# Gathering a quarter of the destination offsets while the third table is built, and computing the spline weights after that table

### What is the reference?

```python
edge_index = jnp.stack([src, dst])
h = jnp.maximum(_layernorm(x, axis=-1), 0.0)
x = x + _L0_gnn_ref(h, edge_weight, edge_attr_3, edge_index, ...)   # radial network times spherical harmonics, summed by dst
h = jnp.maximum(_layernorm(x, axis=-1), 0.0)
x = x + _L1_gnn_ref(h, edge_index, edge_attr_3, ...)
...
# in _L1_gnn_ref: row, col = src, dst
h = jax.nn.elu(h @ stn3_w + stn3_b)
t = h @ stn4_w + stn4_b                                   # (3125, 3)
new_pseudo = jnp.clip(pseudo + t[col] - t[row], 0.0, 1.0)
basis2, idx2 = spline_basis(new_pseudo)                   # 8 weights and 8 kernels of 5*5*5 for each edge
return spline_conv(x, row, col, basis2, idx2, conv_w, conv_b)
```

### What was edited?

The pass of layer 0 no longer gathers `t_tab` into the row buffers. Instead, GpSimd gathers six tiles behind each group's eight source gathers, straight into a free part of `basis` (612 tiles in all), and the other 204 during the third table's block. The addition of those offsets to `att3` leaves the group's message and is done once for all tiles, and it, the clamp and the spline weights stand in a block of their own between the table and the pass "e3".

```diff
+        t_dst = basis[:, TE * 5:TE * 8].rearrange("p (t k) -> p t k", k=3)
...
                                 gp.indirect_dma_start(rows[key][:, x, k, :], None, table, bass.IndirectOffsetOnAxis(
                                     ap=idx[:, here:here + 1], axis=0)).then_inc(s[f"{key}{x}"], 16)
+                        if "gp_more" in env:
+                            env["gp_more"](gp, g)
...
-        def table_block(name, F, z_tab, more_v=None):
+        def table_block(name, F, z_tab, more_v=None, more_gp=None):
...
+                if more_gp:
+                    @block.gpsimd
+                    def _(gp):
+                        more_gp(gp)
...
+        EARLY = 6
+        SPLIT = EARLY * (TE // G0)
+        t_early, t_late = sem("t_early"), sem("t_late")
+
+        def gather_t(gp, tiles, landed):
+
+            for t in tiles:
+                gp.indirect_dma_start(t_dst[:, t, :], None, t_tab, bass.IndirectOffsetOnAxis(ap=idx1d[:, t:t + 1], axis=0)
+                                      ).then_inc(landed, 16)
...
-                per = 7
+                per = 6
...
-                v.wait_ge(s[f"t{x}"], 16 * G * i + 16 * G)
-                done(v.tensor_tensor(a3, a3, env["rows"]["t"][:, x], ALU.add))
                 v.tensor_tensor(a3, a3, rows[:, :, 32:35], ALU.subtract)
...
-            env.update(sp=sp_prog, a_first=hidden, v_begin=v_begin, pe_first=radial, message=message)
-
-        edge_phase("e0", G0, 4, 6, (("h", h0_tab, idx1s[:, :], 1, C + 3), ("t", t_tab, idx1d[:, :], 1, 3)),
+            env.update(sp=sp_prog, a_first=hidden, v_begin=v_begin, pe_first=radial, message=message,
+                       gp_more=lambda gp, g: gather_t(gp, range(EARLY * g, EARLY * g + EARLY), t_early))
+
+        edge_phase("e0", G0, 4, 6, (("h", h0_tab, idx1s[:, :], 1, C + 3),),
                    32, dst_q, dst_r, layer0)
...
                 vec_norm(v)
-                v.tensor_scalar(att3, att3, 0.0, 1.0, ALU.max, ALU.min).then_inc(s["spline"], 1)
-                v.wait_ge(s["spline"], 1)
-                spline_weights(v, s["spline"], 1, att3, False, spline_tmp)
                 v.wait_ge(s["features"], 1)
                 copy_features(v, nodeT)
 
-        table_block("z3", 32, z3_tab)
+        table_block("z3", 32, z3_tab, more_gp=lambda gp: gather_t(gp, range(SPLIT, TE), t_late))
+
+
+        at[0] = 0
+        spline_tmp = (carve(EP, [TE, 3]), carve(EP, [TE, 3]), carve(EP, [TE, 3, 2]), carve(EP, [TE, 2, 2]), carve(EP, [TE]))
+        with nc.Block() as block:
+            moved = sem("n3_moved")
+
+            @block.vector
+            def _(v):
+                v.wait_ge(t_early, 16 * SPLIT)
+                v.wait_ge(t_late, 16 * (TE - SPLIT))
+                v.tensor_tensor(att3, att3, t_dst, ALU.add).then_inc(moved, 1)
+                v.wait_ge(moved, 1)
+                v.tensor_scalar(att3, att3, 0.0, 1.0, ALU.max, ALU.min).then_inc(moved, 1)
+                v.wait_ge(moved, 2)
+                spline_weights(v, moved, 2, att3, False, spline_tmp)
+
         local_phase("e3", 8, z3_tab, idxz, 7 * 64, 32, spline_conv)
```

More of the change, by code:

```diff
@@ L1435, in build @@
         wst = carve(128, [2, KN * 32], BF16)
-        spline_tmp = (carve(EP, [TE, 3]), carve(EP, [TE, 3]), carve(EP, [TE, 3, 2]), carve(EP, [TE, 2, 2]), carve(EP, [TE]))
         with nc.Block() as block:
             vec_norm, sca_norm = layer_norm(1)
-            s = {k: sem("n0_" + k) for k in ("sum", "turned", "features", "spline")}
+            s = {k: sem("n0_" + k) for k in ("sum", "turned", "features")}
             @block.sync
```

### Where does the old version spend its time?

How to read it: one execution, slowest core, us unless ns; L and a number is a source line. 1 busy time by engine, 2 the same in 40 slices (tenths; PEclk the granted TensorE clock), 3 DMA queues, 4 the chain that set the end, 5 groups by cost and what they waited for, 6 DMA issues and landing times. The chain is left out here.

```text
span 9458.0 us, 95018 instructions
## 1 busy us (share of the span) xinstructions
PE 4792.2 (51%) x22004; PEld 3037.4 (32%) x22011; DVE 5653.2 (60%) x9839; ACT 4180.8 (44%) x10474; POOL 5689.9 (60%) x5692
## 2 busy tenths in 40 slices
PE   6210036654333337777777777533335777743333
PEld 3210035543222223344343432222223444422222
DVE  6210088334999979999999974444447898920000
ACT  0760001333333326777777763333323777743332
POOL 3777700001777747777777750477774777757775
PEclk5555578777555557888888885555557999965655
DMA  1020000988777741111111116766662333320102
GB/s 34 4 36 6 4 18 17 294 287 277 244 243 244 244 119 20 21 20 21 20 21 20 21 19 231 219 175 171 173 161 81 107 108 107 107 25 14 14 14 12
DMA packets 344351, 939.23 MB, mean 99 GB/s; under 512 B 158215, under 2 KB 193247, under 8 KB 331252
## 3 DMA queue, kind: packets, MB, share of 16 engines
q0 software_dynamic: 260032, 608.93, 25.2%
q1 hardware_dynamic: 84232, 329.44, 11.0%
HBM read 647.58 MB, written 290.39 MB: 99 GB/s over the span
## 5 line engine op out<-in xcount | busy, mean ns | idle before, releaser
L793 POOL DMA_INDIRECT work<-z_tab,idxz x1632 | 1680.9, 1030 | 1908.1 <-SPq L784 1409.7
L745 PE MATMUL ps<-work 128*128 128x391 bf16 x9792 | 1921.0, 358 | 818.7 <-ACT work L708 692.0
L828 PE MATMUL ps<-work 128*64 128x125 f32 (+2 forms) x4896 | 1106.7, 415 | 2133.1 <-DVE work L1067 1460.6
L803 ACT ACTIVATE work<-iota_n,recs 128x125 bf16<-128x125 f32 x2448 | 753.0, 387 | 2100.0 <-PE ps L828 2047.9
L828 PEld LDWEIGHTS ps<-work 128*64 128x64 f32 (+2 forms) x4896 | 860.9, 190 | 2380.4 <-issue 2296.5
L745 PEld LDWEIGHTS ps<-work 128*128 128x128 bf16 x9792 | 1001.9, 105 | 1745.0 <-ACT work L708 757.2
L708 ACT ACTIVATE work<-work 128x96 bf16<-128x96 bf16 x4488 | 1211.6, 360 | 118.3 <-DVE work L673 115.0
L1060 DVE TENSOR_TENSOR work<-work,basis 128x512 f32<-128x512 f32 x1224 | 772.4, 693 | 719.3 <-DMA work<-z_tab,idxz 717.4
L643 POOL DMA_INDIRECT work<-zl_tab,idx x816 | 856.3, 1049 | 374.5 <-issue 263.2
L294 POOL DMA_INDIRECT rec_tab<-basis,idx x782 | 790.2, 1011 | 350.8 <-issue 246.5
L643 POOL DMA_INDIRECT work<-h_tab,idx x816 | 776.7, 952 | 349.4 <-issue 248.4
(11 more groups left out here) (300 smaller groups left out, 6897.4 us busy)
## 6 DMA issues: line engine op xcount, KB each, us to landing
z_tab<-work SPq DMA_DIRECT2D x100, 1680.0 KB
z_tab<-work SPq DMA_DIRECT2D x100, 700.0 KB
work<-z_tab,idxz POOLq DMA_INDIRECT x1632, 3.9
work<-ew_tab SPq DMA_DIRECT2D x102, 256.0 KB
z_tab<-work SPq DMA_DIRECT2D x100, 195.0 KB
work<-h_tab,idx POOLq DMA_INDIRECT x816
work<-t_tab,idx POOLq DMA_INDIRECT x816, 2.4
work<-zl_tab,idx POOLq DMA_INDIRECT x816, 2.9
```

What stands on the lines that cost most here:

```text
L745: mm = pe.matmul(ps[:, 2 * u + h, 0:HW], w, ohr[:, x, k, h * HW:(h + 1) * HW], start=False, stop=False, skip_group_check=True)
L793: gp.indirect_dma_start(rows[:, x, k, :], None, table, bass.IndirectOffsetOnAxis(ap=idx[:, g * G + k:g * G + k + 1], axis=0)).then_inc(s[f ...
L803: o = a.activation(square[:, x, k, :], iota_n[:, :], ACT.Square, bias=srcl[:, bass.ds(g * G + k, 1)], scale=-1.0)
L828: mm = pe.matmul(flat[0:F, bass.ds(to[k], P)], out_of(x, k), local[:, x, k, :], start=False, stop=False, skip_group_check=True)
```

### What were the times without the change?

| | |
|---|---|
| median of 3 runs | 9464.26 us (9463.66 to 9482.48) |
| the profiled execution's own time, its span | 9459.75 us, 9458.0 us |
| POOL busy in the span | 5689.9 us (60%), 5692 instructions |
| DVE busy in the span | 5653.2 us (60%) |
| PE busy in the span | 4792.2 us (51%) |
| line 643, gathers from `t_tab` | 816, 813.3 us busy, 997 ns each |
| line 643, gathers from `h_tab` | 776.7 us busy, 952 ns each |
| mean granted TensorE clock | 0.685 |

### Faster or slower?

The kernel needs nearly the same time, 0.45% more.

The kernel after took 9497.5 us (median of 6 runs, 9488.1 to 9523.2) against 9462.0 us before: ratio 1.0045, interval 1.0031 to 1.0060. A later comparison of the same two gave 1.0033 (1.0019 to 1.0047). The change makes the kernel slower, by 0.2 to 0.6%.

The account below looks back on a forecast made before the run. In the first layer's pass, GpSimd's issue and the loop from VectorE's message over ScalarE and TensorE were both put at 20.4 us per group. Pass -25, moved weights +9, crowding +5 gave -11, so 9453 us, range 9412 to 9486.

Parts of the forecast that it names:

- The crowding beside the table: Third table's block: 204 gathers beside its stores, in queues already 0.88 busy, were taken to cost 5 us.
- The pass, put at 25 us faster: First layer's pass: 18 us over 102 groups from the shorter loop, more if GpSimd partly set the pace; 25 us taken.
- the payment of 18 us for the shorter message: First layer's pass: small addition and gap leave the two-group loop, 0.36 us a turn, 0.18 us per group, 18 us.
- The move of the weights, put at 9 us slower: Around the third table: it starts 25.5 us earlier, but clamp, weights, addition and a block follow it; 9 us more.
- The late gathers hide in length: Beside the third table: 204 gathers at 1.28 us are 260 us, about the length of the table's stores, so they hide.
- The way to the other side: Whole kernel slower: loop alone sets the pace, gives 10 us; gathers stretch table 30 us; 9493 us. Slower by over 0.2%: 0.19.

### Why was the prediction wrong?

The forecast was 9453 us, 11 us faster; measured were 9497.5 us against 9462.0 before. The sum was -25 us for the first layer's pass, +9 for the moved weights and +5 for the crowding beside the third table; in the two profiled executions these were -7.5, +8.5 and +25.0 us, 26.0 of the 28.2 us between them. The kernel became slower mainly because the last gathers beside the table, which all read one row, held the DMA engines against the table's stores: about 18 us. The steps, one by one:

**The crowding beside the table, put at 5 us: this step failed, and it is the main cause.** The 204 gathers stretched the table from 261.0 to 286.5 us; with them left out and all else kept it took 261.0 us again. The larger part of the 25.5 us is not crowding by number. The last gathers fetch one and the same row for all 128 partitions, since the tiles without edges are filled with row number 0. In the 40 us in which they run, a gather packet holds a DMA engine for 0.30 us instead of 0.021 us, the gathers' share of the engines goes from 3.2% to 33.9%, and the table's stores fall from 290 to 201 GB/s. With the last 32 gathers reading other rows, same number and same bytes, the table took 266.6 us against 284.5 us for the unchanged kernel beside it, and the kernel 9474.4 against 9499.8 us, no longer to be told from the kernel before (ratio 1.0006, 0.9996 to 1.0016). So about 18 us of the 23.5 to 25.5 us come from the addresses that the last gathers read, and the 5.6 us left (266.6 against 261.0) are what I had put at 5. That it is the repetition of a row, and not where row 0 lies, is my reading of how the tiles are filled; no run repeated a row other than a table's first. A related sign stood in the trace of before, at the end of the first layer's pass, where the source gathers (`h_tab`) and the destination gathers (`t_tab`) of the empty tiles both name row 0. Its DMA part from 5560 to 5580 us, and then, for comparison, its gathers' queue from 5400 to 5420 us:

```profile
DMA packets 512, 0.16 MB, mean 8 GB/s; under 512 B 384, under 2 KB 512, under 8 KB 512
...
q0 software_dynamic: 512, 0.16, 49.5%
...
work<-t_tab,idx POOLq DMA_INDIRECT x8, 3.3
work<-h_tab,idx POOLq DMA_INDIRECT x8
```

```profile
q0 software_dynamic: 489, 0.16, 8.0%
```

Most of that share is not the gathers that the change moved. In the kernel after, whose last groups gather source rows of empty tiles but destination rows of tiles with edges, the same 20 us show nearly as much:

```profile
q0 software_dynamic: 448, 0.15, 43.5%
```

By packet size in the trace of before, the packets of eight source rows (1,120 bytes) took 1.10 us there against 0.13 us from 5400 to 5420 us, and those of eight destination rows (96 bytes) only 0.12 against 0.06 us. So a second table, with its row 0 elsewhere, shows the slow packets too, and the moved gathers were slowed far more beside the table's stores (0.60 us for such a packet) than in the pass. There the queues were otherwise nearly idle, and GpSimd went on issuing at its old pace, 80 gathers in the 100 us from 5500 us against 781 in the 1000 us before them. The change carried the destination gathers to a place where the queues are 0.88 busy.

The Trainium skill (DMA: Bandwidth & Descriptors, section "Queues, rings and completion order") says that an engine goes round robin between its queue rows, a packet at a time. The runs do not show the order itself, but they fit it: where the gathers' packets are short the stores keep 88% of the engines, and where each takes 0.30 us, the stores keep 51%.

**The pass, put at 25 us faster: mis-sized, it gave 7.5 us.** I had said that GpSimd's issue of 16 gathers per group and a loop over VectorE's message, ScalarE's placement and TensorE's scatter stand at the same pace, and that the loop would stay. That holds. With 14 gathers per group the pass took 2129.4 us and with 8 it took 2129.6 us, so less of GpSimd's work buys nothing more; with a quarter left out of ScalarE's placements (its copies of message pieces into the matrices that TensorE scatters with) it fell to 2095.7 us, where VectorE, busy for 96% of the time, was the limit. What failed is the payment of 18 us for the shorter message. With the addition gone and 16 gathers kept, the pass took 2137.3 us, the 2136.9 us of before: the addition had no part in the pace there. The gain is the step from GpSimd's issue down to the loop right below it, 0.07 us per group. How much of it the shorter message gives once GpSimd is off the pace was not measured by itself; it is at most these 7.5 us. The trace of before had both signs: GpSimd never waited for another engine, so its issue was the pace, and VectorE already waited for TensorE in 28 of 49 groups, so the next limit lay right below it.

**The move of the weights, put at 9 us slower: right.** The table starts 25.5 us earlier, and 34.0 us stand behind it, 8.5 us more. The addition is 2.71 us of that. With all gathers in the pass, the weights ahead of the table and behind it gave 9481.1 and 9483.1 us, too close to tell apart; the stretches of the traces show the cost, 5.5 us without the addition.

**The late gathers hide in length: right.** The last one is issued at 5937.4 us, and the table's last copy starts at 5979.2 us. Their length was not what they cost.

**The way to the other side** named both failures, 10 us of gain and a table 30 us longer, and gave 9493 us. That it lies so near 9497.5 is in part luck: it had the loop alone as the pace of the pass, where GpSimd's issue set it, and it named no reason for the 30 us. Still, I took it for the less likely one without a row that spoke against it.

What stays open: with 32 rows instead of 128 in each late gather the table still took 270.6 us, 9.6 us too long, with the gathers on the engines for only 1.4% of the time. It is not the repeated row: over the last of these gathers a packet took 0.009 us and the stores kept 86.5% of the engines. Whether it is GpSimd's own work per gather or the 31 to 32 packets that each one still makes was not separated, nor why the repeated row is slow with eight rows to a packet and not with two. The difference of 3.8 us in the pass that gathers from the third table is within that pass's scatter (1104 to 1131 us over the ten profiles).

### What carries over to other kernels?

Work moved beside a stage "where its engine is idle" is paid for in what it shares with that stage: ask for the share of the DMA queues there, and price the moved transfers by their time on the engines where they run now, by stretch and not by their mean. Look at the filler too: it is often the same address again and again, and cheap only as long as nobody needs the queues; spread the row numbers of the filler over the table (as the run with other rows did), or leave its tiles out, which was not tried. And where two limits stand within one per cent, lifting one is worth only the distance to the other, and a short wait on the other in most turns shows that it is near.

### What did the runs show of the hardware?

- Beside the table's stores, indirect gathers of one row of 12 bytes into all 128 partitions held the DMA engines about fourteen times as long as those of the rows of real edges (0.30 against 0.021 us per packet), with the same number of rows and bytes, and took the engines from the other queue's stores while they lasted (290 to 201 GB/s). On nearly idle queues, at the end of the first layer's pass, a packet with eight such rows took only 0.12 against 0.06 us, but one with eight rows of 140 bytes took 1.10 against 0.13 us.
- With 32 partitions to a gather, two rows to a packet, the repeated row cost nothing extra: 0.009 us per packet beside the same stores.
- A gather of 32 rows made as many packets as one of 128 rows, 31 to 32, half of them of 4 bytes, but all of them together held the engines for 1.4% of the time instead of 7.0%. On GpSimd it took 0.90 us in the mean instead of 0.98 us: the issue hardly depends on the rows.
